# The first layer's input projection by one level of Strassen's method

### Which function is being tuned?

```python
# x: (64, 128, 512) f32, cond: (64, 512), Wx0, Wh0: (512, 2048), Wx1, Wh1: (512, 512)
def lstm(x, h0, Wx, Wh, b):
    xz = einsum('ntd,dk->ntk', x, Wx) + b          # the projection that is changed
    c0 = zeros_like(h0)
    def step(carry, xz_t):
        prev_h, prev_c = carry
        ai, af, ao, ag = split(xz_t + prev_h @ Wh, 4, axis=1)
        next_c = sigmoid(af) * prev_c + sigmoid(ai) * tanh(ag)
        next_h = sigmoid(ao) * tanh(next_c)
        return (next_h, next_c), next_h
    return scan(step, (h0, c0), over the 128 steps of xz)
def rnn(x, h0, Wx, Wh, b):
    xw = einsum('ntd,dh->nth', x, Wx) + b
    return scan(lambda h, xw_t: tanh(xw_t + h @ Wh), h0, over the 128 steps of xw)
x = x + lstm(x, cond, Wx0, Wh0, b0)
x = x + rnn(x, cond, Wx1, Wh1, b1)
```

### Which lines change?

The projection of blocks 4 to 31 (those with `k + 1 >= DIRECT`) is cut in two in each direction: features (512 = 2 x 256), gate columns (2048 = 2 x 1024) and places in time (256 = 2 x 128 columns of x). Seven half-sized products with sums of quarters of x and of the weights replace the eight. In a block, PE issues 7 x 2 groups of 24 matmuls with 128 columns; before, it issued 16 chunks of 12 matmuls with 256 columns. ACT reads four of the groups' kinds into `xz` (quarters of 128 columns); DVE adds the others onto `xz` (`sum_c11`, `sum_c12`, `sum_c21`, `sum_c22`) and forms four sums of x per block (`sums_of_x`), which are then split like x. The sums of the weights (`sums_of_t`, four pieces, with their own splits `hi_of_t` and `lo_of_t`) are made once, in blocks 1 and 2, in a region of SBUF freed for them. For this room, gates, cell sums and RNN states are computed in place, the output is added onto `y1` (three buffers), and the RNN's output leaves in that order. The first weights have one common scale where they had two, so all four of their pieces are looked at before the first is scaled; the two scales of a block (x and y) are computed together in four steps where they took seven and a reciprocal each. The maximum of x moves from step 2 to step 1, its scales from step 3 to step 2, its splits from step 1 to step 0.

```diff
+DIRECT = 4
+Q = BT * N // 2
+KH = C // 2
...
+X12, X22, X11, X21 = range(4)
+S3, S1, S2, S4 = range(3, 7)
+T1, T3, T4_NEGATIVE, T2 = range(4)
+FIRST, SECOND = slice(0, Q), slice(Q, 2 * Q)
...
+        self.direct = k + 1 < DIRECT
+        self.summed = DIRECT <= k + 1 < NB
+        self.summed_before = k >= DIRECT
+        self.second_weights = k in (1, 2)
...
+            def read_into(k, tile, m, columns, biases, js):
+                for j in js:
+                    last = nc.scalar.activation(xz[1 - k.parity][:, m + j, columns], quarter(tile, j), ACT.Identity,
+                                                bias=biases[:, j:j + 1], scale=unscale_x[1 - k.parity][:, :])
+                return last
+            def read_a0(k, g, js):
+                m = g * GROUP
+                act.wait_ge(m1_done, k.groups_before() + g + 1)
+                last = read_into(k, ps_proj[g], m, FIRST, bias[:, m:m + GROUP], js)
+                if js[-1] == GROUP - 1:
+                    last.then_inc(a0_read, 1)
...
+            def hi_of_sums(b):
+                act.wait_ge(x_summed, 4 * (b - DIRECT + 1))
+                nc.scalar.activation(sums_part(0), x_sums[:, :, :, :].rearrange("p k t q -> p k (t q)"), ACT.Copy,
+                                     scale=scale_xy[b % 3][:, 0:1]).then_inc(x_hi_ready, 1)
...
+                    if operands:
+                        hi_of_second_rows(k.b + 1)
+                        hi_of_first_rows(k.b + 1)
                     if k.rnn_before if s == 0 else k.rnn:
-                        rnn_tanh(k.early_rnn_step(s), state_before=k.steady or s >= 2)
+                        rnn_tanh(k.early_rnn_step(s))
+                    if operands and k.summed:
+                        hi_of_sums(k.b + 1)
+                    if summed and s == 1:
+                        act.wait_ge(x_unscaled, k.b + 2)
+                    if summed and s == 2:
+                        read_a1(k, 0, range(0, 4))
+                    if summed and s == 3:
+                        read_a2(k, 0, range(0, 4))
...
+                        if summed and s == 1:
+                            read_a0(k, 0, range(0, 1))
+                        if summed and s == 2:
+                            read_a1(k, 1, range(0, 1))
+                        if summed and s == 3:
+                            read_e5(k, 1, range(0, 1))
...
+                        if summed and s == 1:
+                            read_a0(k, 0, range(1, 4))
+                            read_a0(k, 1, range(0, 1))
+                        if summed and s == 2:
+                            read_e5(k, 0, range(0, 4))
+                        if summed and s == 3:
+                            read_e5(k, 1, range(1, 4))
+                            read_a2(k, 1, range(0, 1))
...
+                        if summed and s == 1:
+                            read_a0(k, 1, range(1, 4))
+                        if summed and s == 2:
+                            read_a1(k, 1, range(1, 4))
+                        if summed and s == 3:
+                            read_a2(k, 1, range(1, 4))
...
+            def sums_of_x(b):
+                first, second = xT[b % XB][:, 0:KH, :], xT[b % XB][:, KH:C, :]
+                sums = {i: x_sums[:, :, i - S3, :] for i in (S1, S2, S3, S4)}
+                done = 4 * (b - DIRECT)
+                if b == DIRECT:
+                    dve.wait_ge(t_lo_ready, 2 * T_PIECES)
+                else:
+                    dve.wait_ge(x_lo_ready, parts_of_x(b))
+                nc.vector.tensor_tensor(sums[S1], first[:, :, SECOND], second[:, :, SECOND],
+                                        ALU.add).then_inc(x_summed, 1)
+                nc.vector.tensor_tensor(sums[S3], first[:, :, FIRST], first[:, :, SECOND],
+                                        ALU.subtract).then_inc(x_summed, 1)
+                dve.wait_ge(x_summed, done + 1)
+                nc.vector.tensor_tensor(sums[S2], sums[S1], first[:, :, FIRST],
+                                        ALU.subtract).then_inc(x_summed, 1)
+                dve.wait_ge(x_summed, done + 3)
+                nc.vector.tensor_tensor(sums[S4], second[:, :, FIRST], sums[S2],
+                                        ALU.subtract).then_inc(x_summed, 1)
...
+            def lo_of_sums(b):
+                dve.wait_ge(x_hi_ready, parts_of_x(b) + 3)
+                hi, lo = (sums_part(v) for v in range(2))
+                nc.vector.scalar_tensor_tensor(lo, x_sums[:, :, :, :].rearrange("p k t q -> p k (t q)"),
+                                               scale_xy[b % 3][:, 0:1], hi,
+                                               ALU.mult, ALU.subtract).then_inc(x_lo_ready, 1)
+            def sums_of_t(n):
+                dve.wait_ge(t_loaded, 32 * (n + 1))
+                b11, b12, b21, b22 = (stage_t[:, i, :] for i in range(4))
+                nc.vector.tensor_tensor(b11, b12, b11, ALU.subtract).then_inc(t_summed, 1)
+                nc.vector.tensor_tensor(b12, b22, b12, ALU.subtract).then_inc(t_summed, 1)
+                dve.wait_ge(t_summed, 4 * n + 1)
+                nc.vector.tensor_tensor(b22, b22, b11, ALU.subtract).then_inc(t_summed, 1)
+                dve.wait_ge(t_summed, 4 * n + 3)
+                nc.vector.tensor_tensor(b21, b21, b22, ALU.subtract).then_inc(t_summed, 1)
...
+            def group_rows(g):
+                return slice(g * GROUP, (g + 1) * GROUP), slice(MH + g * GROUP, MH + (g + 1) * GROUP)
+            def as_group(tile):
+                return tile.rearrange("p (m q) -> p m q", m=GROUP)
+            def sum_c11(k, g):
+                rows = xz[1 - k.parity][:, group_rows(g)[0], FIRST]
+                dve.wait_ge(m2_done, k.groups_before() + g + 1)
+                dve.wait_ge(a0_read, k.groups_before() + g + 1)
+                nc.vector.scalar_tensor_tensor(rows, as_group(ps_more[g]), unscale_x[1 - k.parity][:, :], rows,
+                                               ALU.mult, ALU.add).then_inc(c11_ready, 1)
+            def sum_c12(b, g):
+                rows = xz[b % 2][:, group_rows(g)[1], FIRST]
+                dve.wait_ge(m3_done, 2 * (b - DIRECT) + g + 1)
+                dve.wait_ge(a1_read, 2 * (b - DIRECT) + g + 1)
+                nc.vector.scalar_tensor_tensor(rows, as_group(ps_diff[:, :]), unscale_x[b % 2][:, :], rows,
+                                               ALU.mult, ALU.add).then_inc(c12_ready, 1)
+            def sum_c22(k, g):
+                upper, rows = (xz[1 - k.parity][:, half, SECOND] for half in group_rows(g))
+                dve.wait_ge(a2_read, k.groups_before() + g + 1)
+                dve.wait_ge(e5_read, k.groups_before() + g + 1)
+                nc.vector.tensor_tensor(rows, rows, upper, ALU.add).then_inc(c22_ready, 1)
+            def sum_c21(k, g):
+                rows = xz[1 - k.parity][:, group_rows(g)[0], SECOND]
+                dve.wait_ge(m4_done, k.groups_before() + g + 1)
+                nc.vector.scalar_tensor_tensor(rows, as_group(ps_more[g]), unscale_x[1 - k.parity][:, :], rows,
+                                               ALU.mult, ALU.add).then_inc(c21_ready, 1)
...
+                if operands:
+                    lo_of_second_rows(k.b + 1)
+                if summed and s == 3:
+                    sum_c22(k, 0)
...
+                if operands:
+                    lo_of_first_rows(k.b + 1)
...
+                if summed and s == 1:
+                    sum_c11(k, 0)
+                if summed and s == 3:
+                    sum_c21(k, 0)
...
+                if operands and k.summed:
+                    lo_of_sums(k.b + 1)
+                if summed and s == 1:
+                    sum_c11(k, 1)
+                if summed and s == 3:
+                    sum_c22(k, 1)
+                    sum_c21(k, 1)
...
+                rnn_sum(r, first=k.rnn_first and s == 1)
+                if k.summed_before and s == 0:
+                    sum_c12(k.b, 1)
+                if k.summed and s == 3:
+                    sum_c12(k.b + 1, 0)
...
+                    if k.load_x and not k.prologue:
+                        if s == 1:
+                            dve.wait_ge(x_all_maxed, k.b + 2)
+                            max_of_x(k.b + 2)
+                        if s == 2:
+                            scales_of_block(k.b + 2)
+                            unscale_of_x(k.b + 2)
+                    if k.second_weights:
+                        if s % 2 == 0:
+                            sums_of_t(BT // 2 * (k.b - 1) + s // 2)
+                        else:
+                            lo_of_t(BT // 2 * (k.b - 1) + s // 2)
+                    if k.load_x and k.b + 2 >= DIRECT and s == (3 if k.b + 2 == DIRECT else 2):
+                        sums_of_x(k.b + 2)
...
+            def group_products(tile, weights, i, start):
+                terms = [(kk, w, v) for kk in range(KH) for w, v in ((0, 0), (0, 1), (1, 0))]
+                for j in range(GROUP):
```

(203 more changed lines are left out.)

276 lines of the change are left out of this document (143 added, 133 removed).

### What did one profiled run look like?

One profiled execution on the slowest core, in us unless ns is written; L12 is line 12 of the kernel. 1 busy time (PEld: TensorE's weight loads), 2 busy tenths in 40 slices (PEclk: granted clock), 3 DMA queues, 4 the chain that ended last, 5 costly groups with the idle time before them and its releaser, 6 DMA issues.

```text
span 1766.7 us, 61636 instructions
## 1 busy us (share of the span) xinstructions
PE 1720.7 (97%) x28304; PEld 1622.7 (92%) x28304; DVE 1219.2 (69%) x2695; ACT 750.8 (42%) x1632; POOL 18.9 (1%) x43
## 2 busy tenths in 40 slices
PE   5899999999999999999999999999999999999997
PEld 4899999999999999999999999999999999999996
DVE  8876666666666666666666666666676666666667
ACT  4544444444434444444444344444434444444443
POOL 1000000000000000000000000000000000000000
PEclk9999999999999999999999999999999999999999
DMA  7000000000000000000000000000000000000000
GB/s 277 2 14 26 26 26 7 21 26 26 26 16 12 26 26 26 26 14 14 26 26 26 26 3 26 26 26 26 14 15 26 26 26 26 8 20 26 14 14 26
DMA packets 15044, 48.13 MB, mean 27 GB/s; under 512 B 1344, under 2 KB 1472, under 8 KB 14784
## 3 DMA queue, kind: packets, MB, share of 16 engines
q1 hardware_dynamic: 14640, 44.06, 6.9%
q10 hardware_dynamic: 144, 0.13, 0.0%
HBM read 27.40 MB, written 16.78 MB: 25 GB/s over the span
## 4 chain that ended last, share of the span: by engine, by line
PE 74%; DVE 16%; ACT 7%; issue 2%; DMA 0%; POOL 0%; ACTq 0%; DVEq 0%; POOLq 0%
PE ps_proj L793 39%; PE ps_ig L804 7%; PE ps_fo L804 7%; PE ps_ig L805 4%; PE ps_fo L805 4%; PE ps_rnn L804 3%; DVE x_lo L575 2%; PE ps_ig L808 2%; PE ps_fo L808 2%; PE ps_rnn L805 2%; DVE z_ig L583 2%; DVE z_fo L583 1%; DVE z_lo_ig L580 1%; DVE z_lo_fo L580 1%; PE ps_fo L807 1%
## 5 line engine op out<-in xcount | busy, mean ns | idle before, releaser
L793 PE MATMUL ps_proj<-x_hi,wx_hi 128*128 128x256 f16 x2016 | 550.9, 273 | 26.4 <-DVE wx_lo L539 20.7
L793 PE MATMUL ps_proj<-x_hi,wx_lo 128*128 128x256 f16 x2016 | 550.7, 273 | 0.0
L793 PE MATMUL ps_proj<-x_lo,wx_hi 128*128 128x256 f16 x2016 | 550.7, 273 | 0.0
L804 PE MATMUL ps_ig<-h_parts,wh_hi 128*128 128x128 f16 x3072 | 355.9, 220 | 6.0 <-DVE wh_lo L539 3.9
L804 PE MATMUL ps_fo<-h_parts,wh_hi 128*128 128x128 f16 x3072 | 354.5, 220 | 0.0
L805 PE MATMUL ps_ig<-h_parts,wh_lo 128*128 128x64 f16 x3072 | 352.3, 193 | 0.0
L805 PE MATMUL ps_fo<-h_parts,wh_lo 128*128 128x64 f16 x3072 | 351.1, 193 | 0.0
L804 PEld LDWEIGHTS ps_ig<-h_parts,wh_hi 128*128 128x128 f16 x3072 | 288.2, 98 | 7.3 <-issue 4.1
L804 PEld LDWEIGHTS ps_fo<-h_parts,wh_hi 128*128 128x128 f16 x3072 | 287.6, 98 | 0.2 <-DVE wh_lo L539 0.2
L805 PEld LDWEIGHTS ps_ig<-h_parts,wh_lo 128*128 128x128 f16 x3072 | 274.3, 98 | 0.0
L805 PEld LDWEIGHTS ps_fo<-h_parts,wh_lo 128*128 128x128 f16 x3072 | 273.6, 98 | 0.0
(11 more groups left out here) (115 smaller groups left out, 3436.6 us busy)
## 6 DMA issues: line engine op xcount, KB each, us to landing
xT<-in_x SPq DMA_DIRECT2D x32, 512.0 KB, 3.5
out<-arena SPq DMA_DIRECT2D x32, 512.0 KB, 2.6
arena<-in_Wx SPq DMA_DIRECT2D x5, 1024.0 KB, 9.0
arena<-in_Wh SPq DMA_DIRECT2D x5, 1024.0 KB, 13.9
h0T<-in_h ACTq DMA_DIRECT2D x1, 128.0 KB, 4.6
bias<-in_biases SPq DMA_DIRECT2D x1, 10.0 KB, 11.7
```

What stands on the lines that cost most here:

```text
L793: last = nc.tensor.matmul(result, weights[w][:, k, columns:columns + P], moving(v, k), start=(n == 0), stop=(n == len(terms) - 1))
L804: nc.tensor.matmul(whole, hi, both, start=(k == 0), stop=False)
```

### What were the times without the change?

| | before |
|---|---|
| measured, median of three | 1768.53 us |
| the profiled execution | 1768.45 us, span 1766.7 us |
| PE busy | 1720.7 us, 97% |
| DVE busy | 1219.2 us, 69% |
| ACT busy | 750.8 us, 42% |
| TensorE clock granted | 0.998 of full speed |
| DVE busy, from 880 to 935 us | 37.75 us |
| ACT busy, from 880 to 935 us | 22.65 us |

### Faster or slower?

| | before | after |
|---|---|---|
| measured, median of four runs each | 1768.52 us (1768.38 to 1769.22) | 1755.07 us (1754.58 to 1755.39) |
| span of the profiled execution | 1766.7 us | 1753.6 us |
| PE busy | 1720.7 us, 97% | 1664.9 us, 95% |
| DVE busy | 1219.2 us, 69% | 1406.8 us, 80% |
| ACT busy | 750.8 us, 42% | 861.9 us, 49% |

The account below looks back on a forecast made before the run. The prediction took DVE to bound the changed kernel at 53.5 us a block, eating up PE's gain: 1768.5 + 0 (28 blocks) + 17 (second weights) = about 1786 us, slower, range 1742 to 1814.

Parts of the forecast that it names:

- PE's price: Steady block on PE: 56 ns per 128-column matmul, 336 matmuls costing 18.8 us in place of 21.0, block about 51.3 us.
- The bound: Steady block after the change: DVE, no longer PE, sets its length, at 53.5 us a block.
- PE's gain would be eaten up: Over the 28 summed blocks: DVE's extra work cancels PE's saving, 0 us, uncertain by nearly 1 us a block.
- 17 us of preparation: Blocks 1 and 2: second weights cost DVE four pieces of about 5.8 us, 23 us, some 6 hidden in slack.
- The length of before: Block in the kernel before: (953.9 - 98.2)/16 = 53.5 us.
- the size of DVE's chain: DVE before: waits for PE only 2.0 us in a 55 us window, so its chain needs about 51.3 us a block.
- The net cost of DVE's new work: Per summed block on DVE: added work less hiding and ACT's shorter reads, some 2.2 us net.
- The added busy time: DVE per summed block: combinations 6.0 us, sums 1.7, splitting about 1.0, less some 0.8 of scale arithmetic; nearly 8 us.
- 5.7 us were to be saved: DVE per block: about 4.5 us hidden in waits for ACT (gates, tanh, rounded y), perhaps 1.2 from ACT's shorter reads.
- the start: First weights' common scale reorders the start, DVE doing the same work; nothing counted.
- The other side: Combinations hide almost wholly, DVE under 52 us, 1.5 us or more earned in 28 blocks: about 1740 us; faster by over 0.2%: 0.3.

### Why was the prediction wrong, and what happened?

**The main cause of the outcome.** The seven half-sized products did shorten PE's work in a steady block, but DVE, with the answers of ACT inside its chain, took over as the engine that sets the block before the whole gain was earned. A steady block fell from 53.76 to 52.82 us; over blocks 3 to 29 that is 24.5 us, and 6.5 us more came behind them. The start and the preparation of the second weights gave 17.8 us back, and 13.1 us of the span were left, 13.5 us in the medians. With the sums of x and DVE's additions onto `xz` shrunk to one element per partition in the changed kernel the block was 51.44 us and the kernel took 1718.13 us; with 32 matmuls fewer a block instead it stayed at 52.81 us and took 1753.87 us. So PE could do a block in 51.44 us, and DVE's additions cost 1.38 us of that in each.

**The gain has two parts.** With the old projection in all blocks and the rest of the change kept, the kernel took 1762.35 us and its steady block 53.40. The rearrangement alone earned 0.36 us a block, about 10.8 us over 30 blocks, and cost 5.1 us at the start. The trace ties the 0.36 us to a single gap of PE in step 1, behind a DVE made late by the splits of x, which the change moved to step 0; no run moved the splits alone. The seven products themselves then earned 1762.35 - 1755.07 = 7.3 us (beside these two the kernel before took 1768.07 and 1768.52 us, so this holds to about half a microsecond): 14.7 in the 27 steady blocks (53.40 to 52.86 on average), 5.8 in the last two, less 13.3 in blocks 1 and 2.

**PE's price was right.** 56 ns for a matmul of 128 columns and 2.2 us less PE a block were predicted, and so a floor of about 51.3 us. Two lines of the timeline of PE after, 48 matmuls apart:

```profile
922.45 0.22 PE L1091 MATMUL ps_proj<-x_hi,wx_hi 128*128 128x128 f16 x1
...
925.12 0.22 PE L1091 MATMUL ps_ig<-x_hi,wx_hi 128*128 128x128 f16 x1
```

That is 2.67/48 = 55.6 ns at a granted clock of 1.00, each with weights of its own, and the measured floor was 51.44. The Trainium skill, page "TensorE: Matmul & The Clock Gate", section "Wait — 56ns, not 53.3ns?", gives the columns over 2.4 GHz plus about 2.5 ns, 55.6 ns for 128; this trace agrees.

**The bound was named rightly, its size was not.** The prediction said that DVE would bind and that PE's gain would be eaten up: 53.5 us a block after against 53.5 before, so that the 17 us of preparation alone would decide, about 1786 us. Both numbers missed. The length of before was a mean over 16 blocks that held the short block 1 (49.26 us); a steady one took 53.76. And 52.82 was measured after. Of this difference of 0.94 us, 0.26 comes from the length before and 0.68 from the length after; over the 27 blocks it is 0.91 us on average, the 24.5 us that were forecast as 0, and it turned the sign.

**The step that failed is the size of DVE's chain.** DVE's own chain before was put at 51.3 us, from its waits for PE alone. With 64 of the 192 projection matmuls of a block left out the kernel before ran at 49.95 us a block. DVE's waits for ACT fell by 1.3 us a block in that run: they had been waits for PE, passed on by ACT, whose chunk readings stood ahead of the gates and of y. The slack was taken at least 1.35 us too small.

**The net cost of DVE's new work was put too low.** It was predicted as 2.2 us; 52.82 less 49.95 is 2.9 us for all that the change does on DVE, or somewhat more, as 49.95 is an upper bound, so by luck this second miss made up for half of the first. Behind the 2.2 us stand two terms. The added busy time was put at nearly 8 us and was 6.1: a combination runs for 0.74 us, but the next instruction starts 0.65 us after it (946.78 and 947.43 us in the trace of the changed kernel). And 5.7 us were to be saved beside waits for ACT and by its shorter reads, where it was about 3, half of the 6.1. That such hiding works was right: two combinations shrunk to one column took 0.9 us of busy time off a block and 0.16 us off its length.

**Blocks 1 and 2, the start and the end.** The preparation of the second weights was put at 17 us and measured at 12.6 us against before, and at 13.3 us against the kernel with the old projection in all blocks. For the start nothing was counted; it cost 5.2 us. The common scale of the first weights waits for the maxima of all four pieces, so ACT began to scale them at 20.59 us in place of 15.98 (first before, then after), and PE waited 25.2 us for the first split where it had waited 20.7:

```profile
15.98 3.89 ACT L351 ACTIVATE wx_hi<-arena,scale_all 128x2048 f16<-128x2048 f32 x2 [5.80 <-DVE scale_all L534]
```

```profile
20.59 3.89 ACT L429 ACTIVATE wx_hi<-arena,scale_all 128x2048 f16<-128x2048 f32 x2 [11.22 <-DVE scale_all L697]
```

In the last two blocks nothing was counted, and 6.1 us were earned: block 30 has no further x to look at and sum, so DVE had less to do (39.45 us busy, against 42.65 in a steady block), and the block took 50.04 us against 53.76 before. PE was busy for 49.89 us of it, so DVE caught up with PE there; this is read from the trace, and no run tried it.

**The other side, as it was priced.** For combinations that hide almost wholly 1740 us were forecast, with 1.5 us or more earned a block; 0.94 was earned. In us: 1768.5 + 5.2 (start) + 12.6 (blocks 1 and 2) - 24.5 (27 blocks) - 6.5 (the rest) = 1755.3, against 1755.07 measured.

### What carries over to other kernels?

When work is taken off one engine of two that run near their limits, find the other's own floor before pricing the gain. A wait for a third engine is not part of that floor if the third engine stood waiting for the first; ask what it did just before it answered. Additions to such an engine are nearly free beside a wait that stays (here 0.74 us of work cost 0.08 us) and cost more elsewhere (all of them together at least 1.38 us a block, the two cheap ones 0.16), so count them place by place. And take a period from neighbouring blocks, not from a mean that holds the first ones.

### What did the runs show beyond the expected?

- DVE set the block at 42.65 us busy of 52.82, 81%, while PE was busy for 98% of it. The Trainium skill, page "Perfetto Trace Analysis", section "Identifying the Most-Contended Engine", takes the engine with the highest occupancy for the one to work on first, and judges TensorE by its weight loads' busy share, which was 96% here (50.69 us of 52.82). Either share would name PE, and the measurements decide otherwise: taking 1.6 us of busy time from PE left the block at 52.81 us, and shrinking DVE's sums and additions brought it to 51.44.
- In the kernel before, delays of some 0.36 us recurred in every steady block of an already full PE. The waits of PE show them as 0.2 us at most, 30 times, 5.7 us in all over the span, since the modelled end of a matmul covers part of the gap. The start times show them whole (0.46 us apart in place of 0.11), and 30 times 0.36 us are the 10.8 us that the kernel with the old projection and the rest of the change gained over its blocks 1 to 30.
